# Moving the last gathers and additions of a two-expert routed layer into the attention layer behind it

## The chip, the cores and the metric

One core of a Trainium2 chip runs the whole program in one launch. The metric is the device time of that launch in microseconds (us); the kernel before takes 3738.47 us (median of 3 runs, 3735.68 to 3741.70). The profiled execution that all rows come from took 3736.97 us.

The engines are named as the profile names them: PE (matmuls), DVE (the vector engine), ACT (the scalar engine, here mostly exponentials), POOL (GpSimd) and SP, which here only issues DMAs. Each engine works off its own instructions in order and waits on semaphores for the others.

## The reference

The model keeps one residual tensor x of 8 batches of 512 tokens of 256 numbers and adds eight layers to it, one after the other:

```python
x = x + _L0_xcond_ref(_layernorm(x), ctx_1024, ctx_1024, ...)   # attention, 16 heads
x = x + _L0_ffn_ref(_layernorm(x), ...)
x = x + _L1_xcond_ref(ctx_1024, _layernorm(x), ...)             # windowed attention
x = x + _L1_ffn_ref(_layernorm(x), ...)                         # 16 experts, the two best of each token
x = x + _L2_xcond_ref(_layernorm(x), ctx_1024, ctx_1024, ...)   # attention, 16 heads
x = x + _L2_ffn_ref(_layernorm(x), ...)                         # attention with groups
x = x + _L3_xcond_ref(ctx_1024, _layernorm(x), ...)
x = x + _L3_ffn_ref(_layernorm(x), ...)                         # 8 experts, the best of each token

# _L1_ffn_ref
topk_w, topk_i = jax.lax.top_k(x @ router_weight, 2)
topk_w = softmax(topk_w)
gu = einsum('th,ehf->tef', x, gate_up_proj) + gate_up_proj_bias
act = (up + 1.0) * gate * sigmoid(gate * 1.702)                 # gate, up: clipped halves of gu
out = einsum('tei,eih,te->th', act, down_proj, scores) + scores @ down_proj_bias

# _L2_xcond_ref: q from the normalized x, k and v from the context
scores = einsum('blhe,bshe->bhls', qh, kh) * tau + delta
out = einsum('bhls,bshd->blhd', softmax(scale * scores), vh) @ Wo.T + bo
```

The two layers that meet at the change are L1_ffn (L1f in the code) and L2_xcond (L2x).

## The kernel before

Every layer is a class with one method per engine, and the program of an engine is the methods of the eight layers one after the other. A layer starts when the counter `layer_done` has reached its number. The residual lies in SBUF all the time as X, 128 partitions by 32 token tiles by 256 (4 tiles for each of the 8 batches). Everything else of a layer lies in one arena, whose addresses the next layer uses again.

**L1f** (class TopTwo) normalizes x, picks two experts for each token, scatters the tokens to DRAM (scr_r) in expert order, and works through 80 blocks of 128 rows: POOL fetches a block by indirect DMA (L2102), PE, ACT and DVE compute it, and SP stores the result to DRAM (scr_y, L1905). When all 80 blocks are stored, the results come back to their tokens. POOL issues 64 indirect DMAs of 128 rows of 1 KB (L2119): for each batch 4 for the first expert and 4 for the second, into Y, which has room for two batches. DVE waits for the 8 of a batch and does 8 times X = Y * weight + X (L2233 for the first expert, L2239 for the second). Only then does DVE raise `layer_done`.

**L2x** (class Attention, also used for L0x and, with `grouped`, for L2f) starts with loads by SP (L405, the last of them `wk`), which DVE awaits. DVE computes the statistics of batch 0 (L159), POOL the reciprocal root (L211), DVE the normalized tile (L201), and the same for batch 1. Then DVE raises `ready` behind two memsets of V (L854, L856, L858); ACT waits for `ready` before its first instruction (the copy L763). PE, ACT, POOL and DVE project q, k and v of batches 0 and 1: POOL splits q and k into three bf16 parts (`parts`: L798, L800, L804, four instructions each) and spreads v (`spread_values`: L813). SP writes the parts to DRAM and reads them back stacked by head. PE and DVE then do the maxima of the first eight heads of batch 0 (L558 and L943; L954 and L955 end a group of four heads).

The main loop runs over batches, 16 heads and 4 tiles of 128 keys or queries; one tile is one step. In each step PE does the maxima of a tile two groups of heads ahead (L558, three PSUM banks) and the scores of the tile (L588, two banks), and DVE reduces the maxima (L943). ACT turns each score tile into exponentials (L736) and writes them to PT; PT has room for 8 heads, that is 32 tiles, two groups of four heads. In the second step of each head PE multiplies the exponentials of the group before with v (`values`, L604), one key tile k of its four heads at a time. The first exponential of a group waits until all values of the group two before are done (counter `o_ps`, raised once a group). Between the tiles stand the side tasks of the table SIDE, at fixed (head, step) places: the projections of batch b+2, the transposes and the output of the batch before. DVE does the statistics of batch b+2 in head 0, combines them in head 1 and normalizes in head 2 (L172, L178 to L186, L192). POOL's order in the loop is, for each b: reciprocal root of batch b+2, `spread_values(b + 1)`, `parts(b + 2, "q")`, `parts(b + 2, "k")`.

## Time and profile before

| What | Value |
|---|---|
| Median of 3 runs | 3738.47 us |
| Profiled execution | 3736.97 us |
| Its span | 3735.2 us |
| Busy: PE, DVE, ACT, POOL | 80%, 58%, 44%, 20% of the span |
| Last stage of L1f (first to last POOL gather) | 1548.6 to 1628.9 us |
| L2x, its main loop | about 1710 to 2247 us |

The span is the time from the first to the last recorded instruction; the execution adds 1.77 us to it. The busy shares are averages over eight layers with different limits, so they say little of the place of the change. The stretches around 1548 to 1720 us and the main loop behind them are what has to be read.

### The profile page before, as it was taken

The page shows a single profiled execution, that of the slowest core. Times are in us where ns is not written, and L with a number is a line of the kernel's source. Part 1 is how long each engine was busy: PE and PEld are TensorE (multiplying, and loading weights), DVE is VectorE, ACT ScalarE, POOL GpSimd, SP SyncE. Part 2 cuts the span into 40 slices and gives each one's busy share as a digit, 9 for nine tenths or more (in the row PEclk, how much of TensorE's full clock was granted, in tenths as well). Part 3 has the DMA queues.
Part 4 walks back from the last instruction along what each step waited for, and adds up shares of the span by engine and source line. Part 5 has one row for each costly group of instructions (what it writes and reads, how often), then busy time and mean ns, then how long its engine had stood idle before and what let it go on. Part 6 is the DMA issues. An engine that isn't in the chain of part 4 may idle for free.

```text
span 3735.2 us, 45165 instructions
## 1 busy us (share of the span) xinstructions
PE 3001.6 (80%) x14840; PEld 1577.4 (42%) x14841; DVE 2160.4 (58%) x4708; ACT 1654.0 (44%) x3038; POOL 739.1 (20%) x984
## 2 busy tenths in 40 slices
PE   5999996890976777428999993579999887798998
PEld 2333332440865645213334333424434335665555
DVE  6777775579253645347777754366666644553223
ACT  2766665477221133125666660246656651221221
POOL 3232210000010633453222200122122101003003
PEclk8999998995976599758999996779999997799999
DMA  4323220012012223323322211122222201222113
GB/s 124 92 72 89 75 66 30 0 74 96 15 40 97 84 89 95 90 93 82 97 67 75 85 26 37 51 79 64 82 74 59 61 19 48 90 113 78 40 40 106
DMA packets 179385, 260.68 MB, mean 70 GB/s; under 512 B 26665, under 2 KB 145746, under 8 KB 178546
## 3 DMA queue, kind: packets, MB, share of 16 engines
q1 hardware_dynamic: 165618, 221.37, 19.6%
q0 software_dynamic: 13568, 36.72, 3.2%
q8 instruction: 117, 1.92, 0.2%
q14 instruction: 82, 0.67, 0.1%
HBM read 169.81 MB, written 87.39 MB: 69 GB/s over the span
## 4 chain that ended last, share of the span: by engine, by line
PE 65%; DVE 14%; ACT 8%; issue 5%; POOL 5%; DMA 2%; SPq 1%; DVEq 0%; POOLq 0%; ACTq 0%
PE psB L604 9%; PE psS L588 8%; PE psB L558 6%; PE psS L2463 4%; PE psB L645 3%; DVE arena L943 3%; ACT arena L736 3%; PE psS L1973 2%; DVE arena L1727 2%; PE psB L2484 2%; PE psS L645 2%; PE psS L1221 2%; PE psS L1503 2%; POOL arena L2119 2%; PE psS L558 2%
## 5 line engine op out<-in xcount | busy, mean ns | idle before, releaser
L736 ACT ACTIVATE arena<-psS 128x512 f32<-128x512 f32 x1536 | 874.6, 600 | 583.5 <-PE psS L588 577.0
L943 DVE TENSOR_REDUCE arena<-psB 128x1 f32<-128x512 f32 x1196 | 794.9, 686 | 337.6 <-PE psB L558 328.4
L588 PE MATMUL psS<-arena 103*128 103x512 bf16 x1536 | 590.5, 387 | 33.4 <-ACT arena L736 24.7
L558 PE MATMUL psB<-arena 101*128 101x512 bf16 x1196 | 479.0, 402 | 71.9 <-ACT arena L727 41.9
L604 PE MATMUL psB<-arena 128*32 128x512 f32 x3072 | 415.5, 615 | 4.7 <-ACT arena L736 4.7
L943 DVE TENSOR_REDUCE arena<-psS 128x1 f32<-128x512 f32 x340 | 233.3, 686 | 88.1 <-PE psS L558 85.6
L558 PEld LDWEIGHTS psB<-arena 101*128 101x128 bf16 x1196 | 117.9, 99 | 345.1 <-DVE arena L943 198.7
L588 PEld LDWEIGHTS psS<-arena 103*128 103x128 bf16 x1536 | 150.1, 99 | 225.1 <-ACT arena L736 143.0
L798 POOL TENSOR_TENSOR arena<-arena 128x256 bf16<-128x256 f32 x180 | 112.7, 658 | 625.2 <-ACT arena L773 593.8
L211 POOL TENSOR_TENSOR rstd<-lnA,nhalf 128x4 f32<-128x4 f32 x48 | 48.9, 1018 | 849.8 <-DVE lnA L168 607.6
L2463 PE MATMUL psS<-arena 128*128 x312 | 146.3, 612 | 22.1 <-ACT arena L2561 21.9
L558 PE MATMUL psS<-arena 101*128 101x512 bf16 x340 | 134.7, 396 | 12.6 <-DMA arena<-scr_k 8.9
L1727 DVE TENSOR_REDUCE arena<-arena 128x1 f32<-128x1024 f32 x96 | 116.3, 1214 | 44.8 <-ACT arena L1600 43.9
L2713 DVE TENSOR_TENSOR arena<-arena,psS 128x512 f32<-128x512 f32 x39 | 26.8, 688 | 191.0 <-ACT arena L2569 191.0
L645 PE MATMUL psB<-xnT,arena 128*128 128x512 f32 x168 | 90.6, 666 | 46.1 <-ACT xnT L763 25.3
L604 PEld LDWEIGHTS psB<-arena 128*32 128x32 f32 x3072 | 61.3, 108 | 147.6 <-issue 141.0
L1973 PE MATMUL psS<-arena 128*128 x320 | 92.0, 412 | 31.2 <-issue 30.2
L1570 PE MATMUL psS<-arena 128*128 128x256 f32 x192 | 44.2, 394 | 89.8 <-DVE arena L1794 89.8
L813 POOL TENSOR_TENSOR arena<-arena 128x256 f32<-128x256 f32 x96 | 58.2, 637 | 277.3 <-PE psS L612 182.2
L800 POOL TENSOR_TENSOR arena<-arena 128x256 f32<-128x256 f32 x180 | 112.8, 659 | 0.0
L637 PE MATMUL psB<-ident,xn 128*128 128x128 f32 x64 | 11.5, 310 | 124.0 <-DVE xn L201 122.5
L804 POOL TENSOR_TENSOR arena<-arena 128x256 bf16<-128x256 f32 x180 | 110.4, 645 | 3.5
(526 smaller groups left out, 5263.6 us busy)
## 6 DMA issues: line engine op xcount, KB each, us to landing
scr_q<-arena SPq DMA_DIRECT2D x48, 384.0 KB, 2.9
scr_k<-arena SPq DMA_DIRECT2D x48, 384.0 KB, 4.0
arena<-scr_q SPq DMA_DIRECT2D x96, 192.0 KB, 2.9
arena<-scr_q SPq DMA_DIRECT2D x288, 64.0 KB, 2.8
arena<-scr_k SPq DMA_DIRECT2D x96, 192.0 KB, 3.2
arena<-scr_k SPq DMA_DIRECT2D x288, 64.0 KB, 3.0
scr_y<-arena SPq DMA_DIRECT2D x119, 128.0 KB, 1.7
arena<-in_ctxT SPq DMA_DIRECT2D x16, 512.0 KB, 3.9
```

What stands on the lines that cost most here:

```text
L558: pe.matmul(self.MB[m % len(self.MB)], self.QS[0:MAXROW, h, t * P:(t + 1) * P], self.KS[0:MAXROW, h, :], start=True, stop=True).then_inc(s ...
L588: pe.matmul(psS[:, n % self.NB, :], self.KS[0:self.USED, h, k * P:(k + 1) * P], self.QS[0:self.USED, h, :], start=True, stop=True).then_in ...
L604: ins = pe.matmul(psB[HP * j:HP * j + HP, 2, :], self.V[b % 2][:, k, h * VH:h * VH + HP], self.PT[h % (2 * HJ)][:, k, :], start=(k == 0), ...
L645: ins = pe.matmul(to, w[:, k, r * P:(r + 1) * P], x[:, k, :], start=(k == 0), stop=(k == KD - 1))
L736: a.activation(self.PT[h % (2 * HJ)][:, k, :], psS[:, n % self.NB, :], ACT.Exp).then_inc(self.s_exp, 1)
L798: q.tensor_tensor(to[1][:, k, c], f32[:, k, c], to[0][:, k, c], ALU.subtract)
L800: ins = q.tensor_tensor(f32[:, k, c], f32[:, k, c], to[0][:, k, c], ALU.subtract)
L804: ins = q.tensor_tensor(to[2][:, k, c], f32[:, k, c], to[1][:, k, c], ALU.subtract)
L943: v.tensor_reduce(self.nm[:, t, h:h + 1], self.MB[m % len(self.MB)], AXX, ALU.max, negate=True).then_inc(self.a_max, 1)
L1727: return v.tensor_reduce(self.mc[:, col, i:i + 1], src, AXX, ALU.max, apply_absolute_value=True)
L1973: ins = pe.matmul(psS[:, q % 2, 0:2 * I1], self.xgT[q % 2][:, k * P:(k + 1) * P], self.gu[:, bass.ds(e * KD + k, 1), :].rearrange("p a f - ...
L2463: ins = pe.matmul(self.banks(i)[:, c, :], self.xgT[i % 2][:, k * P:(k + 1) * P], w[:, bass.ds(e * KD + (KD + k), 1), :].rearrange("p a f - ...
```

## The change

The 64 gathers and the 64 additions leave the end of L1f. They become two methods of TopTwo, `gather(q, b)` and `add(v, b, c, t)`, that L2x calls (it gets L1f as `prior`). L1f's DVE now raises `layer_done` when all 80 blocks are stored, and L1f's POOL waits for that.

In L2x, POOL gathers batch 0 first, then does the reciprocal root of batch 0, gathers batch 1 and does the root of batch 1. Batches 2 and 3 are gathered behind the first projections, and batch b+4 in pass b of the loop, between the parts of q and those of k. DVE adds batch 0 ahead of its statistics, batch 1 ahead of its own, batch 2 right ahead of the main loop, and batch b+3 in pass b, one addition at the start of each of the heads 8 to 15. Y, the weights and the row numbers of L1f move to the end of the arena, where L2x now leaves room: the exponentials of all three Attention layers get a ring of 24 tiles in place of 32. `place` works out ahead which tile each exponential takes, and how many of the `values` steps must be done before. `o_ps` now counts each `values` step (four a group), and the exponentials of steps 0 and 2 of each head wait for it.

```diff
+            RING = 6 * T
...
-                self.PT = [g([P, T, S]) for _ in range(2 * HJ)]
+                self.ring = g([P, self.RING, S])
...
+            def place(self):
+
+                free, self.slot, self.freed = [(k, 0) for k in range(self.RING)], {}, {}
+                for c in range(B * HT):
+                    for j in range(HJ):
+                        for k in range(T):
+                            self.slot[c, j, k], self.freed[c, j, k] = free.pop(0)
+                            if k == 1 and c:
+                                free += [(self.slot[c - 1, h, j], (c - 1) * T + j + 1) for h in range(HJ)]
...
-                if k == T - 1:
-                    ins.then_inc(self.o_ps, 1)
+                ins.then_inc(self.o_ps, 1)
...
-                if k == 0 and h % HJ == 0:
-                    c = b * HT + h // HJ
-                    if c >= 2:
-                        a.wait_ge(self.o_ps, self.base["o_ps"] + c - 1)
+                at = b * HT + h // HJ, h % HJ, k
+                if k == 0 or k == 2:
+                    last = max(self.freed[at], self.freed[at[0], at[1], k + 1])
+                    if last:
+                        a.wait_ge(self.o_ps, self.base["o_ps"] + last)
                 a.wait_ge(self.s_ps, self.base["s_ps"] + n + 1)
-                a.activation(self.PT[h % (2 * HJ)][:, k, :], psS[:, n % self.NB, :], ACT.Exp).then_inc(self.s_exp, 1)
+                a.activation(self.ring[:, self.slot[at], :], psS[:, n % self.NB, :], ACT.Exp).then_inc(self.s_exp, 1)
...
                 if not self.grouped:
-                    self.norm.gpsimd(q, 0)
-                    self.norm.gpsimd(q, 1)
+                    for b in range(2):
+                        if self.prior:
+                            self.prior.gather(q, b)
+                        self.norm.gpsimd(q, b)
...
+                if self.prior:
+                    for b in (2, 3):
+                        self.prior.gather(q, b)
                 for b in range(B - 2):
...
                     parts(b + 2, "q")
+                    if self.prior and b + 4 < B:
+                        self.prior.gather(q, b + 4)
                     parts(b + 2, "k")
...
+                    self.added(v, 0)
                     self.norm.stats(v, ch, 0)
...
                     ch.link(v.memset(self.V[0], 0.0))
+                    self.added(v, 1)
                     self.norm.stats(v, ch, 1)
...
+                self.added(v, 2)
                 late = []
                 for b in range(B + 1):
                     for n in range(H):
...
+                        if self.prior and b + 3 < B and n >= H // 2:
+                            self.prior.add(v, b + 3, (n - H // 2) // T, n % T)
...
+            def added(self, v, b):
+
+                if self.prior:
+                    for c in range(2):
+                        for t in range(T):
+                            self.prior.add(v, b, c, t)
+                    v.wait_ge(self.prior.x_up, B + b + 1)
...
+                q.wait_ge(layer_done, self.index + 1)
+
+            def gather(self, q, b):
+
+                if b >= 2:
+                    q.wait_ge(self.x_up, B + b - 1)
+                for c in range(2):
+                    for t in range(T):
+                        n = b * T + t
+                        q.indirect_dma_start(self.Y[b % 2][:, c, t, :], None, scr_y,
+                                             bass.IndirectOffsetOnAxis(ap=self.row[c][:, n:n + 1], axis=0)
+                                             ).then_inc(self.gath[b % 2], 16)
...
-                for b in range(B):
-                    v.wait_ge(self.gath[b % 2], 16 * 2 * T * (b // 2 + 1))
...
-                v.wait_ge(self.x_up, 2 * B)
+                v.wait_ge(self.x_up, B)
+                for u in range(2):
+                    v.wait_ge(self.y_out[u], 16 * NT // 2)
                 v.sem_inc(layer_done, 1)
```

How the instructions stand on the engines. POOL before, from the last fetches of L1f (L2102) over its 64 gathers (L2119) into L2x (L211 the two roots, L798 to L804 the parts of q, L813 the values of batch 0):

```order
L2102 DMA arena<-scr_r,arena 128x256 x80
L2119 DMA arena<-scr_y,arena 128x256 x64
L211 TENSOR_TENSOR rstd<-lnA,nhalf 128x4 x2
L798 TENSOR_TENSOR arena<-arena 128x256 x4
L800 TENSOR_TENSOR arena<-arena 128x256 x4
L804 TENSOR_TENSOR arena<-arena 128x256 x4
L813 TENSOR_TENSOR arena<-arena 128x16x16 x4
```

The same place now, and the entry of the main loop, where L2163 is the gather, L814 to L820 are the parts of q or k and L829 is the spreading of the values:

```order
L2143 DMA arena<-scr_r,arena 128x256 x80
L2163 DMA arena<-scr_y,arena 128x256 x8
L211 TENSOR_TENSOR rstd<-lnA,nhalf 128x4
L2163 DMA arena<-scr_y,arena 128x256 x8
L211 TENSOR_TENSOR rstd<-lnA,nhalf 128x4
L814 TENSOR_TENSOR arena<-arena 128x256 x4
...
L829 TENSOR_TENSOR arena<-arena 128x16x16 x4
L2163 DMA arena<-scr_y,arena 128x256 x16
L211 TENSOR_TENSOR rstd<-lnA,nhalf 128x4
L814 TENSOR_TENSOR arena<-arena 128x256 x4
L816 TENSOR_TENSOR arena<-arena 128x256 x4
L820 TENSOR_TENSOR arena<-arena 128x256 x4
L2163 DMA arena<-scr_y,arena 128x256 x8
L814 TENSOR_TENSOR arena<-arena 128x256 x4
```

Eight gathers now stand ahead of each of the first two roots, sixteen behind the values of batch 1 and ahead of the root of batch 2, and eight between the parts of q and of k in each of the first four passes.

DVE before, at the start of L2x, from the last additions of L1f (L2239) to the memset behind the statistics of batch 1:

```order
L2239 SCALAR_TENSOR_TENSOR X<-arena,X 128x256 x4
L159 BN_STATS bst<-X 128x6 x4
...
L201 TENSOR_SCALAR xn<-X,lnA,rstd 128x256 x4
L854 MEMSET arena 128x1148
L159 BN_STATS bst<-X 128x6 x4
...
L168 SCALAR_TENSOR_TENSOR lnA<-lnA 128x4
L856 MEMSET arena 128x1148
```

And now (L2174 is the addition, L878 and L881 are the memsets):

```order
L2174 SCALAR_TENSOR_TENSOR X<-arena,X 128x256 x8
L159 BN_STATS bst<-X 128x6 x4
...
L201 TENSOR_SCALAR xn<-X,lnA,rstd 128x256 x4
L878 MEMSET arena 128x1148
L2174 SCALAR_TENSOR_TENSOR X<-arena,X 128x256 x8
L159 BN_STATS bst<-X 128x6 x4
...
L168 SCALAR_TENSOR_TENSOR lnA<-lnA 128x4
L881 MEMSET arena 128x1148
```

Eight additions stand ahead of each of the two statistics; the second eight, with their wait for the gathers of batch 1, stand ahead of what raises `ready`.

DVE now at the entry of the main loop and in heads 8 and 9 of the first pass (L981 is the reduction of the maxima, L172 the statistics, L992 and L993 end a group of heads):

```order
L992 CAST arena<-arena 128x4x4
L993 TENSOR_TENSOR arena<-arena 128x4x4
L2174 SCALAR_TENSOR_TENSOR X<-arena,X 128x256 x8
L981 TENSOR_REDUCE arena<-psS 128x1
L172 BN_STATS bst<-X 128x6
...
L993 TENSOR_TENSOR arena<-arena 128x4x4
L2174 SCALAR_TENSOR_TENSOR X<-arena,X 128x256
L981 TENSOR_REDUCE arena<-psS 128x1
L981 TENSOR_REDUCE arena<-psB 128x1 x2
L981 TENSOR_REDUCE arena<-psS 128x1
L2174 SCALAR_TENSOR_TENSOR X<-arena,X 128x256
L981 TENSOR_REDUCE arena<-psB 128x1 x2
```

Before, the rows are the same without those of L2174.

## Rows read from the trace of the kernel before

**Rows 1.** The page, its first line: the span.

```profile
span 3735.2 us, 45165 instructions
```

**Rows 2.** Stretches: start and end, length, busy us by engine, clock, DMA.

```profile
core 0: us, PE busy (x) PEld busy (x) DVE busy (x) ACT busy (x) POOL busy (x), PEclk, DMA share, GB/s
1550.00:1635.00 85.00, 0.00 (x0) 0.00 (x0) 26.71 (x64) 0.00 (x0) 60.96 (x63) 0.50 0.34 99
1844.00:1911.00 67.00, 64.84 (x347) 25.50 (x346) 49.37 (x95) 44.98 (x84) 17.86 (x29) 1.00 0.28 77
1710.00:2247.00 537.00, 513.77 (x2731) 200.24 (x2731) 373.99 (x709) 355.69 (x663) 107.13 (x174) 0.99 0.25 70
```

**Rows 3.** Timeline, L1f's end to L2x: start, us, engine, instruction [idle before <-releaser].

```profile
1548.58 0.94 POOL L2119 DMA_INDIRECT arena<-scr_y,arena  x1 [21.81 <-DMA scr_y<-arena]
...
1560.10 1.67 DVE L2233 SCALAR_TENSOR_TENSOR X<-arena,X 128x256 f32<-128x256 f32 x4 [17.72 <-DMA arena<-scr_y,arena]
1561.09 1.11 POOL L2119 DMA_INDIRECT arena<-scr_y,arena  x1 [0.30 <-issue]
...
1628.90 0.95 POOL L2119 DMA_INDIRECT arena<-scr_y,arena  x1 [0.30 <-issue]
1631.66 1.67 DVE L2233 SCALAR_TENSOR_TENSOR X<-arena,X 128x256 f32<-128x256 f32 x4 [6.85 <-DMA arena<-scr_y,arena]
1633.37 1.67 DVE L2239 SCALAR_TENSOR_TENSOR X<-arena,X 128x256 f32<-128x256 f32 x4
...
1639.88 1.41 DVE L159 BATCH_NORM_STATS2 bst<-X 128x6 f32<-128x256 f32 x4 [4.83 <-DMA arena<-in_L2x_wk]
...
1642.28 1.09 POOL L211 TENSOR_TENSOR rstd<-lnA,nhalf 128x4 f32<-128x4 f32 x1 [12.43 <-DVE lnA L168]
...
1643.48 1.38 DVE L201 TENSOR_SCALAR xn<-X,lnA,rstd 128x256 f32<-128x256 f32 x4
...
1645.05 1.01 DVE L854 MEMSET arena<- 128x1148 f32 x1 [0.19 <-issue]
...
1646.10 1.41 DVE L159 BATCH_NORM_STATS2 bst<-X 128x6 f32<-128x256 f32 x4
...
1650.03 0.58 ACT L763 COPY xnT<-psB 128x512 f32<-128x512 f32 x1 [104.10 <-DVE arena L858]
```

**Rows 4.** Line 2119, the gathers: duration, and time to landing.

```profile
L2119 POOL DMA_INDIRECT arena<-scr_y,arena x64: 944/947/1152, 1548.6 to 1628.9; - x64
...
DMA to landing us min/median/max: 2.7/2.7/3.1
```

**Rows 5.** Timeline of POOL, entry of the main loop and first pass.

```profile
1695.67 2.42 POOL L813 TENSOR_TENSOR arena<-arena 128x256 f32<-128x256 f32 x4
...
1745.57 2.42 POOL L804 TENSOR_TENSOR arena<-arena 128x256 bf16<-128x256 f32 x4
1756.85 2.42 POOL L798 TENSOR_TENSOR arena<-arena 128x256 bf16<-128x256 f32 x4 [8.87 <-ACT arena L773]
...
1761.72 2.42 POOL L804 TENSOR_TENSOR arena<-arena 128x256 bf16<-128x256 f32 x4
1781.26 1.01 POOL L211 TENSOR_TENSOR rstd<-lnA,nhalf 128x4 f32<-128x4 f32 x1 [17.12 <-DVE lnA L186]
```

**Rows 6.** Timelines of DVE, then PE, entry of the main loop.

```profile
1706.75 0.17 DVE L955 TENSOR_TENSOR arena<-arena 128x16 bf16<-128x16 f32 x1
1710.60 0.69 DVE L943 TENSOR_REDUCE arena<-psS 128x1 f32<-128x512 f32 x1 [3.68 <-PE psS L558]
...
1721.21 0.41 DVE L192 TENSOR_SCALAR xn<-X,lnA,rstd 128x256 f32<-128x256 f32 x1
...
1721.76 1.09 PE L637 MATMUL psB<-ident,xn 128*128 128x128 f32 x4 [0.72 <-DVE xn L192]
```

**Rows 7.** Groups in 1710 to 2247 us: busy, mean ns, idle before and its releasers.

```profile
L736 ACT ACTIVATE arena<-psS 128x512 f32<-128x512 f32 x512 | 290.4, 601 | 176.7 <-PE psS L588 175.1
...
L558 PE MATMUL psB<-arena 101*128 101x512 bf16 x320 | 123.6, 386 | 2.3 <-DVE arena L943 2.2
```

More of the change, by code:

```diff
@@ L1866, in __init__ @@
                 self.cap = [g([P, B * T], U32) for _ in range(2)]
-                self.row = [g([P, B * T], U32) for _ in range(2)]
                 self.nt, self.end, self.one16 = (g([P, E1]) for _ in range(3))
@@ L2783, in sort @@
                     v.tensor_copy(self.te, self.tef).then_inc(self.slot_ok, 1)
-        layers = [Attention("L0x", 0, 0, False), QuantFFN("L0f", 1), Windowed("L1x", 2, 0), TopTwo("L1f", 3),
-                  Attention("L2x", 4, 1, False), Attention("L2f", 5, 2, True), Windowed("L3x", 6, 1), TopOne("L3f", 7)]
+        first, quant, near = Attention("L0x", 0, 0, False), QuantFFN("L0f", 1), Windowed("L1x", 2, 0)
+        routed = TopTwo("L1f", 3)
+        layers = [first, quant, near, routed, Attention("L2x", 4, 1, False, prior=routed), Attention("L2f", 5, 2, True), Windowed("L3x", 6, 1), TopOne("L3f", 7)]
         block = ctx.enter_context(nc.Block())
```

67 lines of the change are left out of this document (34 added, 33 removed).

## The prediction, made before the changed kernel was timed

> **What bounds the kernel now.** I read three views in this order: the busy times by stretch, the timeline between L1f and L2x, and the groups of the main loop. The stretch from 1550 to 1635 us is the one to see first [rows 2]: PE and ACT have no instruction in it, DVE is busy 26.71 of 85 us, POOL 60.96. So 85 us of the span [rows 1] hold only L1f's gathers and additions. The timeline says which of the two sets the pace [rows 3]: the first gather starts at 1548.58, the last at 1628.90, 64 in all, so 80.32 us / 63 = 1.275 us from one to the next. One is busy 0.947 us as a rule [rows 4], the rest is a fixed 0.30 us of issue and, in each batch of eight, some 0.2 us for gathers that meet an addition (1.11 us instead of 0.95). DVE waits 6.85 us for the last batch's data and then needs 3.38 us (1631.66 to 1635.04) for its eight additions. POOL's issue is the bound of this stage, and the stage ends the layer.
>
> The main loop, by contrast, is PE's: 513.77 of 537 us busy, at a clock of 0.99 of the full 2.4 GHz, and 64.84 of 67 in one of its stretches [rows 2]. ACT stands idle 175.1 us there, waiting for PE's scores; PE waits for DVE's reductions only 2.2 us in the larger of its two groups of maxima [rows 7]. DVE is busy 49.37 and POOL 17.86 of those 67 us. So work of DVE and POOL that goes into the loop has cover, and work ahead of the loop has not.
>
> **The change part by part.** *What goes.* All stays as it is up to 1548.58, when the last block is stored. From there L2x starts, instead of after 1635.04. What is late next is batch 0 of the gathers: SP's loads end 4.8 us after the start of a layer (DVE waits 4.83 us for them [rows 3]), the gathers need longer. The first addition can start as before at 1560.10, its eight take 3.38 us, and the statistics of batch 0 follow at about 1563.5; one more hop of a semaphore from DVE to POOL at 0.2 us (as the 0.19 us of issue ahead of the memset L854) makes it 1563.7. Before they began at 1639.88. Term one: -76.2 us.
>
> *The second batch of gathers, ahead of `ready`.* From here I count in the times of before. POOL finishes the root of batch 0 at 1642.28 + 1.09 = 1643.37. Only now can it issue the gathers of batch 1, from 1643.57: the eighth starts 7 x 1.253 us later at 1652.34 (1.253 without the meetings: 0.95 + 0.30), lands 2.76 us later (1628.90 to 1631.66), and DVE adds from 1655.1 to 1658.5. Before, the statistics of batch 1 began at 1646.10. Behind DVE's wait stand those statistics, the memsets and `ready`, and behind `ready` all of ACT: its first copy came straight after, at 1650.03, after 104.10 us idle. PE's projections wait for that copy, POOL's parts for ACT, SP for POOL. Nothing here has slack. Term two: +12.4 us.
>
> The Trainium skill (SBUF — State Buffer, "SBUF: two separate sides") says that GpSimd cannot write a DMA's descriptors while DVE runs an operation in a two-port mode, which it names for copies and, under "Who interferes with whom", tensor_scalar. The normalization (1.38 us) and perhaps the memset (1.01 us) run just as batch 1 is gathered [rows 3]; if they shut POOL out in full, term two would be 2.4 us larger. The additions, which the page does not count as such, stretched two gathers by about 0.2 us in all, so the rows show that some meeting costs a little; I keep it out of the sum.
>
> *The third batch, ahead of the loop.* POOL ends the values of batch 1 at 1695.67 + 2.42 = 1698.1, now 12.4 later at 1710.5. Sixteen gathers follow; those of batch 2 are issued by 1720.5 and have landed at 1710.7 + 8.77 + 2.76 = 1722.3. DVE, at the end of its first maxima (1706.75, now 1719.3), waits for them and adds until 1725.7. Its first reduction of the loop, which waited 3.68 us for PE, would have come at 1710.60 + 12.4 = 1723.0. So DVE enters 2.7 us late. It has little idle time until the last part of the normalization at 1721.21, for which PE waits 0.72 us [rows 6], so I pass on nearly all of it. Term three: +2.3 us. The gathers of batch 3 end at 1730.6 on POOL; the root of batch 2, queued behind them, is wanted about 1732, so it is not late.
>
> *Gathers in the loop.* Four times eight, 10.0 us of POOL each. In the first pass POOL ended the parts of q at 1747.99 and waited until 1756.85 for k; the gathers fill this gap and 1.2 us more. The parts of k then end at 1765.3 instead of 1764.1, and the next instruction on POOL came at 1781.26 [rows 5]. Nobody sees it: 0. Without that cover it would be 10 us a pass, four passes. Each batch of them also waits, with the parts of k queued behind, for additions that DVE did a pass earlier; the transfers (1 MB a pass) lie beside a DMA load of 0.25 to 0.28 [rows 2].
>
> *Additions in the loop.* Five passes of eight, each 0.42 us (1.67 us for four). DVE is idle about 17 of 67 us and the three banks of maxima let it lag two tiles of about 1.05 us (537 us over 512 tiles). The cost lies between 0 and 40 x 0.42 = 16.8 us. Where an addition falls beside the outputs and the end of a group, DVE runs without a gap for some us, so not all vanish; nearest is the row in which PE waits 2.2 us for DVE over the whole loop, and I take 2.5 us. Term four: +2.5 us.
>
> *The ring.* By the order of PE's instructions, the `values` step that frees a tile stands 7 to 10 tiles ahead of the scores whose exponential takes it. The exponential waits for those scores anyway, and PE works in order; so the new waits, 244 in each attention layer, are always met already. What is left is the issue of a wait, which ACT does while it idles for PE. From below I bound it at -0.5 us (a group's first exponential no longer waits for a whole group), from above by 0.19 us of issue on each of some 30 tiles a layer where PE waits for ACT: three layers, 17 us. I take 0, as ACT's 175.1 us of idle are the nearest row. L0x and L2f change by this alone.
>
> *Sum.* -76.2 + 12.4 + 2.3 + 2.5 = -59.0 us. The profiled execution took 3736.97 us (its span and 1.77 us around it); less 59.0 it is 3678.0. It stood 1.5 us below the median of the runs, so I forecast 3679.5 us.
>
> **The rivals.** (a) *The additions are not hidden*: DVE's backlog in heads 8 to 15 reaches PE through the banks. For it: two-tile slack is all there is, and an end of a group with a head's output fills DVE. Against: 17 us idle of 67. Then term four is 16.8 instead of 2.5, and the time 3694.
>
> (b) *The gathers of the prologue slow down*, because they meet DVE's work and SP's reads of the stacks. For it: the gathers in L1f's end ran almost alone, 1.11 us instead of 0.95 where they met an addition, and 2.7 to 3.1 us to landing. Against: only batches 1 and 2 count, 16 gathers. At 0.2 us more each and 1 us at landing twice it costs 5 us: 3685.
>
> (c) *The gain is not there because the prologue just waits elsewhere*: the gathers in the loop hold up the parts of k, SP writes them late, and each of the four passes loses its 10 us, while the roots behind them hold up the normalization. That gives 40 us back, 3720. Against it stands the gap of 17.12 us behind the parts of k [rows 5].
>
> (d) *Slower: the ring couples ACT to PE.* If exponentials do wait for `values` steps just ahead of them, PE's two score banks stay full and PE stops too. There are 244 waits a layer, 732 in all; it turns the change slower from 59.0 / 732 = 0.08 us a wait, and at one tile of 1.05 us on one wait in five it costs 154 us, 3833. Against it: the distance of 7 to 10 tiles. Only if the order on PE is not the order of completion does it happen.
>
> **How the numbers follow.** Forecast 0.72, (a) 0.10, (b) 0.10, (c) 0.04, (d) 0.04. The forecast's own range is 3673 to 3686: the runs before lie 6 us apart, and the clock of PE after a shorter idle stretch can go either way. The range that holds 8 in 10 takes in (a): 3672 to 3695. A measurement here tells 0.2%, some 7.5 us, from no change. Faster than that are the forecast, (a), (b) and half of (c), whose loss may be larger: 0.94; within: the other half of (c), 0.02; slower: (d), 0.04.
>
> **What would show it.** The first addition still comes near 1560, the first statistics near 1563.7, PE's first transposes near 1568.7 (1643.48 + 1.38 - 76.2); ACT's first copy comes at about 1586; the main loop starts about 61.5 us earlier (its first reduction at 1710.60 - 76.2 + 12.4 + 2.7 = 1649.5); PE's waits for DVE in the loop grow by a few us at most, and the loop stays near 537 us; ACT shows no idle time that ends by a `values` step, and L0x and L2f keep their length. I am wrong if the loop grows by over 10 us, if gathers of the prologue take over 1.5 us apiece, or if POOL's parts of k come so late that SP's writes of the next batch wait for them.

## The result, and the profile after

| | Before | After |
|---|---|---|
| Median | 3737.07 us (4 runs, 3735.26 to 3741.70) | 3697.68 us (4 runs, 3694.90 to 3704.50) |
| Ratio after to before, 95% interval | | 0.9900 (0.9887 to 0.9914) |
| Span of the profiled execution | 3735.2 us | 3693.1 us |

The change gains 39.4 us. The prediction was a gain of 59, so the time lies 18.2 us above the forecast and 2.7 us above its range. The direction and the main term were right; the question is where a third of the gain went.

The text names the engines in full and the rows by their short names: TensorE (PE), VectorE (DVE), ScalarE (ACT), GpSimd (POOL) and SyncE (SP). A line number is that of the kernel in question, so the cast of the loop is L954 before and L992 after.

I read the profile after by GpSimd's roots (L211), one for each batch, because every part of the chain passes through them. The distance from root to root shows in which step time is lost. Stretches of L2x in the kernel after (start and end, length, busy us by engine, granted clock, DMA share and GB/s):

```profile
1570.48:1589.30 18.82, 1.94 (x8) 1.57 (x8) 9.16 (x32) 0.00 (x0) 8.81 (x10) 0.50 0.20 56
1589.30:1663.88 74.58, 51.43 (x131) 19.84 (x132) 54.83 (x92) 29.45 (x36) 46.37 (x61) 0.68 0.49 122
1663.88:1732.63 68.75, 64.14 (x309) 22.90 (x310) 54.71 (x100) 45.02 (x83) 23.57 (x33) 0.92 0.32 81
1804.04:1875.38 71.34, 67.45 (x358) 27.00 (x357) 57.29 (x106) 46.34 (x86) 26.19 (x38) 1.00 0.34 90
1946.71:2016.23 69.52, 67.11 (x358) 27.13 (x357) 55.07 (x106) 46.18 (x86) 18.44 (x29) 1.00 0.28 78
```

The second to the fourth of these in the kernel before, same columns:

```profile
1648.49:1717.39 68.90, 50.69 (x131) 20.70 (x132) 50.97 (x84) 29.48 (x37) 30.65 (x45) 0.72 0.34 93
1717.39:1781.26 63.87, 61.25 (x309) 22.75 (x309) 47.94 (x92) 44.72 (x83) 15.43 (x25) 0.97 0.31 80
1850.47:1919.67 69.20, 67.04 (x358) 27.06 (x357) 50.60 (x98) 46.15 (x86) 17.86 (x29) 1.00 0.29 78
```

Every stretch has grown: 74.58 against 68.90 us at the loop's entry, 68.75 against 63.87 in the first pass, then 71.34 against 69.20. The last row after, a pass with additions and no gathers, is back at 69.52.

Each kernel was later profiled a second time, unchanged. The two pairs give this budget (after less before, us):

| Step | Predicted | Pair 1 | Pair 2 |
|---|---|---|---|
| start of the program to the first gather | 0 | +2.78 | +0.03 |
| first gather to the root of batch 0 | -76.2 | -74.58 | -75.06 |
| root of batch 0 to root of batch 1 | +12.4 | +12.61 | +12.76 |
| root 1 to root 2 (entry of the loop) | +2.3 | +5.68 | +4.84 |
| root 2 to root 7 (five passes) | +2.5 | +11.65 | +11.37 |
| root 7 to the first root of L2f | 0 | +1.50 | +0.72 |
| L2f, to the first root of L3x | 0 | -0.99 | +9.11 |
| from there to the end | 0 | -0.7 | -1.4 |
| Sum | -59.0 | -42.1 | -37.6 |

The rows from the first gather to L2f repeat within 0.9 us; the ends scatter. The mean of the two sums, -39.9, fits the medians.

**The start of L2x.** Timeline of the kernel after (start, us, engine, instruction, [idle before <-releaser]), which answers [rows 3]:

```profile
1551.36 0.95 POOL L2163 DMA_INDIRECT arena<-scr_y,arena  x1 [21.41 <-DVEq L2289]
...
1560.11 0.94 POOL L2163 DMA_INDIRECT arena<-scr_y,arena  x1 [0.30 <-issue]
1564.67 3.38 DVE L2174 SCALAR_TENSOR_TENSOR X<-arena,X 128x256 f32<-128x256 f32 x8 [19.08 <-DMA arena<-scr_y,arena]
1568.09 1.40 DVE L159 BATCH_NORM_STATS2 bst<-X 128x6 f32<-128x256 f32 x4
1570.48 1.09 POOL L211 TENSOR_TENSOR rstd<-lnA,nhalf 128x4 f32<-128x4 f32 x1 [9.43 <-DVE lnA L168]
1571.72 1.01 POOL L2163 DMA_INDIRECT arena<-scr_y,arena  x1 [0.15 <-issue]
...
1580.62 0.95 POOL L2163 DMA_INDIRECT arena<-scr_y,arena  x1 [0.30 <-issue]
1583.48 3.38 DVE L2174 SCALAR_TENSOR_TENSOR X<-arena,X 128x256 f32<-128x256 f32 x8 [9.14 <-DMA arena<-scr_y,arena]
1590.83 0.58 ACT L779 COPY xnT<-psB 128x512 f32<-128x512 f32 x1 [42.30 <-DVE arena L883]
```

Batch 0 lands 4.56 us after its eighth gather was issued (4.13 in the second profile), not 2.76 as in [rows 3]. Batch 1 lands in 2.86, and VectorE waits 9.14 us for it with all of L2x behind.

**The entry of the loop.** A stretch and then a timeline of the kernel after:

```profile
1646.90:1653.89 6.99, 2.10 (x6) 0.71 (x7) 0.00 (x0) 0.79 (x2) 5.47 (x6) 0.50 1.10 182
```

```profile
1638.06 1.01 POOL L2163 DMA_INDIRECT arena<-scr_y,arena  x1 [0.16 <-issue]
...
1646.62 0.18 DVE L993 TENSOR_TENSOR arena<-arena 128x16 bf16<-128x16 f32 x1
1646.90 0.95 POOL L2163 DMA_INDIRECT arena<-scr_y,arena  x1 [0.32 <-issue]
...
1653.89 3.38 DVE L2174 SCALAR_TENSOR_TENSOR X<-arena,X 128x256 f32<-128x256 f32 x8 [7.10 <-DMA arena<-scr_y,arena]
1657.31 0.69 DVE L981 TENSOR_REDUCE arena<-psS 128x1 f32<-128x512 f32 x1
```

The eighth gather of batch 2 is issued at 1646.90 and its batch is there 6.99 us later. In these 7 us VectorE does nothing, and the DMA engines are busy all the time (share 1.10) with the stacks that the loop needs first.

**A pass of the loop.** Timeline of the kernel after around the third group of heads, GpSimd, VectorE, TensorE:

```profile
1844.53 0.95 POOL L2163 DMA_INDIRECT arena<-scr_y,arena  x1 [0.30 <-issue]
1845.50 2.41 POOL L814 TENSOR_TENSOR arena<-arena 128x256 bf16<-128x256 f32 x4
1847.88 2.40 POOL L816 TENSOR_TENSOR arena<-arena 128x256 f32<-128x256 f32 x4
1850.36 2.63 POOL L820 TENSOR_TENSOR arena<-arena 128x256 bf16<-128x256 f32 x4
...
1846.27 4.05 DVE L992 CAST arena<-arena 128x16 bf16<-128x16 f32 x1
1850.35 0.17 DVE L993 TENSOR_TENSOR arena<-arena 128x16 bf16<-128x16 f32 x1
...
1851.97 0.39 PE L574 MATMUL psB<-arena 101*128 101x512 bf16 x1 [0.91 <-DVE arena L981]
1853.16 0.39 PE L574 MATMUL psS<-arena 101*128 101x512 bf16 x1 [0.59 <-DVE arena L981]
```

The same place in the kernel before:

```profile
1891.21 2.42 POOL L798 TENSOR_TENSOR arena<-arena 128x256 bf16<-128x256 f32 x4 [9.89 <-ACT arena L773]
...
1892.45 0.61 DVE L954 CAST arena<-arena 128x16 bf16<-128x16 f32 x1
```

This is the largest loss. A cast of 128 by 16 numbers (in `negated`) that takes 0.61 us before takes 4.05 after. It ends at 1850.32, when GpSimd's eight subtractions of the parts of k (L814, L816) are through and GpSimd waits for them ahead of L820. The maxima's reductions queue behind the cast, and TensorE waits for them. In the first four passes there is one such instruction each (4.14, 4.11, 4.05 and 4.04 us), at the same place in both profiles. In the first pass it is the subtraction L993, begun in the first of GpSimd's eight, and it ends with the seventh, 0.55 us ahead of the end of the row.

Groups of the loop in the kernel after, 1656 to 2207 us, which answer the last of [rows 7] (busy, mean ns, idle before and its releaser):

```profile
L574 PE MATMUL psB<-arena 101*128 101x512 bf16 x318 | 124.0, 390 | 4.9 <-DVE arena L981 4.9
...
L574 PE MATMUL psS<-arena 101*128 101x512 bf16 x159 | 62.3, 392 | 6.4 <-DVE arena L981 6.4
```

The smaller of the two groups in the kernel before, 1710 to 2247 us:

```profile
L558 PE MATMUL psS<-arena 101*128 101x512 bf16 x160 | 61.9, 387 | 6.0 <-DMA arena<-scr_k 4.6 <-DVE arena L943 1.4
```

TensorE's wait for VectorE in the larger group grew from 2.2 to 4.9 us, and in the smaller one from 1.4 to 6.4. Of the 184.9 us of idle time ahead of ScalarE's exponentials 184.1 end with TensorE's scores, and none with a `values` step.

### The profile page after: what moved, and what is told of

Same layout as the page of the kernel before. It is cut to its first block, busy times and chain, and to the rows that moved or that the text cites. A ratio compares the mean times of both kernels' runs of the same rounds, so it can differ in the third digit from the quotient of the medians.

```text
span 3693.1 us, 45811 instructions
## 1 busy us (share of the span) xinstructions
PE 3005.1 (81%) x14840; PEld 1578.2 (43%) x14841; DVE 2176.9 (59%) x4708; ACT 1654.8 (45%) x3038; POOL 741.5 (20%) x984
## 4 chain that ended last, share of the span: by engine, by line
PE 65%; DVE 14%; ACT 9%; issue 5%; POOL 4%; DMA 2%; SPq 1%; ACTq 0%; DVEq 0%; POOLq 0%
PE psB L620 9%; PE psS L604 8%; PE psB L574 6%; PE psS L2508 4%; PE psB L660 3%; ACT arena L752 3%; DVE arena L981 3%; PE psS L2014 2%; DVE arena L1765 2%; PE psB L2529 2%; PE psS L1259 2%; PE psS L660 2%; PE psS L1541 2%; PE psS L574 1%; ACT arena L789 1%
## 5 line engine op out<-in xcount | busy, mean ns | idle before, releaser
L981 DVE TENSOR_REDUCE arena<-psB 128x1 f32<-128x512 f32 x1196 | 794.1, 685 | 320.7 <-PE psB L574 311.3
L981 DVE TENSOR_REDUCE arena<-psS 128x1 f32<-128x512 f32 x340 | 232.9, 685 | 79.9 <-PE psS L574 77.4
L814 POOL TENSOR_TENSOR arena<-arena 128x256 bf16<-128x256 f32 x180 | 112.5, 657 | 583.6 <-ACT arena L789 552.1
L211 POOL TENSOR_TENSOR rstd<-lnA,nhalf 128x4 f32<-128x4 f32 x48 | 49.1, 1022 | 841.8 <-DVE lnA L168 605.0
L816 POOL TENSOR_TENSOR arena<-arena 128x256 f32<-128x256 f32 x180 | 114.0, 664 | 0.0
L829 POOL TENSOR_TENSOR arena<-arena 128x256 f32<-128x256 f32 x96 | 58.1, 637 | 277.4 <-PE psS L628 182.2
L820 POOL TENSOR_TENSOR arena<-arena 128x256 bf16<-128x256 f32 x180 | 112.1, 654 | 3.5
L2143 POOL DMA_INDIRECT arena<-scr_r,arena x80 | 75.9, 948 | 137.7 <-PE psB L2005 130.6
```

The source lines that it names most:

```text
L814: q.tensor_tensor(to[1][:, k, c], f32[:, k, c], to[0][:, k, c], ALU.subtract)
L816: ins = q.tensor_tensor(f32[:, k, c], f32[:, k, c], to[0][:, k, c], ALU.subtract)
L820: ins = q.tensor_tensor(to[2][:, k, c], f32[:, k, c], to[1][:, k, c], ALU.subtract)
L981: v.tensor_reduce(self.nm[:, t, h:h + 1], self.MB[m % len(self.MB)], AXX, ALU.max, negate=True).then_inc(self.a_max, 1)
```

## The experiments

The first four runs share the kernel before at 3735.27 us (7 runs, 3727.49 to 3745.04), the next four 3738.08 (12 runs), the last four 3739.08 (13 runs). The third column is the profiled time from the first gather to the first root of L2f: the stage that the change is about. It reads 692.7 and 692.0 us in the two profiles after, 735.8 and 737.4 before. Where a stage is called shorter or longer, it is against the first, 692.7. The intervals of the ratios are some 8 us to either side, and the kernel after was timed in another session than these, so differences of a few us between medians say little; I read the stages.

| Kernel | Median; ratio to before (95%) | Stage |
|---|---|---|
| gathers behind the parts of k | 3694.21; 0.9881 (0.9860 to 0.9902) | 682.8 |
| no waits on the ring | 3685.65; 0.9859 (0.9839 to 0.9879) | 683.6 |
| batches 2 and 3 apart | 3694.08; 0.9886 (0.9867 to 0.9905) | 682.3 |
| no additions in the loop | 3701.30; 0.9907 (0.9888 to 0.9926) | 685.3 |
| gathers 0 and 1 first | 3694.39; 0.9877 (0.9856 to 0.9898) | 683.4 |
| ring alone | 3751.23; 1.0035 (1.0024 to 1.0045) | 739.4 |
| one more wait in the parts | 3692.94; 0.9873 (0.9855 to 0.9892) | 684.5 |
| four edits together | 3665.15; 0.9806 (0.9787 to 0.9824) | 664.1 |
| loads behind the gathers | 3712.22; 0.9925 (0.9906 to 0.9945) | 697.1 |
| ring alone, no waits | 3737.15; 0.9996 (0.9985 to 1.0008) | 736.8 |

My theory was that three things eat the gain: the parts of k that now start right behind the gathers, the waits of the ring, and the gathers that land late among other transfers. The rival was that the additions themselves push TensorE, as rival (a) has it.

**1. Gathers of the loop behind the parts of k.**

```diff
                     parts(b + 2, "q")
+                    parts(b + 2, "k")
                     if self.prior and b + 4 < B:
                         self.prior.gather(q, b + 4)
-                    parts(b + 2, "k")
```

> The changed kernel, but in the loop POOL gathers batch b+4 behind the parts of k instead of ahead of them: the same gathers, additions and waits. Theory P (a small DVE instruction at the end of a group of heads is shut out for 4 us by POOL's parts of k, because the gathers have pushed these under it): the cast and subtraction behind the third group of heads fall from 4.1 us to at most 0.6, passes 1 to 3 of L2x, from root to root on POOL, fall from 71.4 to 69.5 us, the jump of 6.1 us in the first pass goes, and the time falls by about 11 us from 3697.7 to 3687. Rival G (the gathers themselves cost: their descriptors or transfers disturb the loop wherever they stand): the passes stay at 71.4 us, the time at 3698.

The same place as above in this kernel:

```profile
1836.26 2.41 POOL L814 TENSOR_TENSOR arena<-arena 128x256 bf16<-128x256 f32 x4 [9.64 <-ACT arena L789]
...
1837.45 0.66 DVE L992 CAST arena<-arena 128x16 bf16<-128x16 f32 x1
```

The cast starts 1.19 us behind the parts of k, as it did before the change (1.24), and no cast is longer than 0.7 us any more; the passes are 62.93 and then 69.51 four times, with all additions and gathers in them. The stage is 9.9 us shorter. So the place of the parts of k costs the 10 us, and neither the gathers nor the additions as such. The median is only 3.5 us lower: L2f took 826.3 us from its first root to L3x's, against 813.4 and 820.6 in the two profiles after.

**2. No waits on the ring.**

```diff
-                if k == 0 or k == 2:
-                    last = max(self.freed[at], self.freed[at[0], at[1], k + 1])
-                    if last:
-                        a.wait_ge(self.o_ps, self.base["o_ps"] + last)
```

> The changed kernel without the exponentials' waits for the values steps (in all three Attention layers); PE's order alone keeps the ring safe, as the scores that each exponential waits for stand behind those steps. Theory W (the waits are always met but each costs ACT about 0.06 us where PE waits for ACT): PE's waits for exponentials in L0x fall from 15.7 us in 44 places to 11.4 us or less in at most 28, a pass from 69.5 to 69.2 us or less, 2.4 us a layer, so the time falls by 5 to 7 us to about 3692. Rival: the 2.8 us by which all stages ahead of L2x had shifted are drift between runs; then a pass of L0x stays at 69.5 us and the time at 3698.

TensorE's order alone keeps the tiles safe, so nothing else changes. The passes of L0x fall from 69.51 to 69.17 us, below the 69.21 before, and so do the loop's passes from the second on. Of the four long operations only the first is left (4.14 us), and why is not shown. The other three casts start 0.65 to 0.71 us behind GpSimd's row, hardly earlier than in the kernel after (0.71 to 0.77), yet take 0.61 to 0.63 us. One of them:

```profile
1839.39 2.41 POOL L810 TENSOR_TENSOR arena<-arena 128x256 bf16<-128x256 f32 x4
...
1840.11 0.61 DVE L988 CAST arena<-arena 128x16 bf16<-128x16 f32 x1
```

The gain of 12 us is therefore two effects: the waits of the ring, and three casts that for an unknown reason were not held up.

**3. Batches 2 and 3 apart.** Batch 2 is gathered behind the first values, batch 3 in the first pass:

```diff
                     spread_values(b)
-                if self.prior:
-                    for b in (2, 3):
-                        self.prior.gather(q, b)
+                    if self.prior and b == 0:
+                        self.prior.gather(q, 2)
                 for b in range(B - 2):
...
+                    if self.prior and b == 0:
+                        self.prior.gather(q, 3)
```

> The changed kernel, but POOL gathers batch 2 right behind the values of batch 0, and batch 3 in the first pass of the loop behind the root of batch 2. Theory D (at the entry of the loop the gathers and SP's reads of the stacks fill the DMA engines, so the gathers of batch 2 need 7.0 us to land instead of 2.8, and the stacks 5 to 6 instead of 3): the gathers of batch 2 land within 3.5 us, DVE's additions ahead of the loop wait for nothing, the first reduction of the loop comes 4 to 5 us earlier against the values of batch 1, and the time falls by about 5 us to 3693. Rival: the DVE additions themselves or POOL's issue set the entry: under 2 us gained, or lost again because the parts of q and k of batch 1 come 1.7 us later.

VectorE begins batch 2 without a wait, and root 1 to root 2 takes 68.58 us, as before the change (68.90): the cost of the entry is the late landing. The first pass has no long cast (62.83), three later ones have (4.05 us each).

**4. No additions in the loop.** The additions of batches 3 to 7 are left out:

```diff
-                        if self.prior and b + 3 < B and n >= H // 2:
-                            self.prior.add(v, b + 3, (n - H // 2) // T, n % T)
+                        if self.prior and b + 3 < B and n == H - 1:
+                            v.wait_ge(self.prior.gath[(b + 3) % 2], 16 * 2 * T * ((b + 3) // 2 + 1))
+                            v.sem_inc(self.prior.x_up, 1)
```

> The changed kernel without the 40 additions of batches 3 to 7 in the loop (their part of the result is left out; the gathers and their waits stay). Theory P (the loop's loss is the shut-out by the parts of k; the additions are hidden): passes 1 to 3 stay within 0.5 us of 71.4 us, pass 4 at 69.5, and the time within 2 us of 3697.7. Rival A (the additions push PE through the banks of maxima): passes 1 to 3 fall to 69.5 us and the time to about 3688.

I had expected the passes to keep their 71.4 us. They fell to 69.51 from the second on, with one long cast (4.11 us) in the first. That looks like the rival, but experiment 1 has the same 69.51 with all additions in place. So what the additions change is when the cast comes, and not whether their work fits: left out, the cast starts 1.16 us behind L814's start instead of 0.77, and takes 0.70 us.

**5. Gathers of batches 0 and 1 first.**

```diff
-                    for b in range(2):
-                        if self.prior:
+                    if self.prior:
+                        for b in range(2):
                             self.prior.gather(q, b)
+                    for b in range(2):
                         self.norm.gpsimd(q, b)
```

> Both gathers of batches 0 and 1 are issued ahead of the first root, in place of one batch ahead of each root. Theory H (the wait for the second batch is a wait for its issue, which stands behind the root of batch 0 on GpSimd): the first root of L2x stays at 1570 us, because the first eight gathers keep their place, and the distance between the two roots falls from 18.8 us to about 10 (6.2 before, and 3.4 for the eight additions), so that the loop starts some 9 us earlier and the whole comes to about 3689 us. Rival D (the second batch waits for the DMA queues, which still bring the weights of L2x in): the landing of both batches stretches, the first root moves to 1573 or later, the distance stays above 14 us, and the whole stays at 3694 to 3698.

The two roots are 9.58 us apart instead of 18.82, and the first comes 19.96 us after the first gather instead of 19.12. So term two was a wait for issue, and it is avoidable. The stage is 9.3 us shorter; three casts of 4.05 us stay. The median is only 3.3 us lower.

**6. The ring alone.** Gathers and additions at the end of L1f, as before the change:

```diff
-Attention("L2x", 4, 1, False, prior=routed)
+Attention("L2x", 4, 1, False)
...
-                q.wait_ge(layer_done, self.index + 1)
+                for b in range(B):
+                    self.gather(q, b)
```

> Only the ring of 24 tiles: the last gathers and additions stand at the end of L1f again, as in the kernel before. Theory W (ScalarE's finer waits on the ring cost TensorE some 0.3 us a pass in each of the three attention layers): the passes of L0x and of L2x are 69.5 us instead of 69.2, with no DVE cast over 1 us, and the whole is 3739 to 3745, 4 to 8 us above the kernel before. Rival (the ring costs nothing by itself; the 69.5 came from other shifts in the changed kernel): passes of 69.2 us and a time within 2 us of the kernel before.

The ring makes the kernel 13.1 us slower (9.0 to 16.8), more than I expected. The passes are 69.51 in both layers, with no long cast. L2f took 828.0 us from its first root to L3x's in this profile, against 814.4 and 811.5 before.

**7. One more wait in the parts.**

```diff
+                    if self.prior:
+                        self.gaps += 1
+                        ins.then_inc(self.gap, 1)
+                        q.wait_ge(self.gap, self.gaps)
                     for k, c in cuts:
                         ins = q.tensor_tensor(f32[:, k, c], f32[:, k, c], to[0][:, k, c], ALU.subtract)
```

> The changed kernel with one more semaphore wait on GpSimd, in L2x alone: behind the first four subtractions of each part (L814) it waits for them to end before the next four (L816), as it already does between the second and the third four. Theory L (VectorE's small cast is shut out for as long as GpSimd runs its subtractions back to back, eight of them, until GpSimd itself waits): the casts that took 4.05 to 4.14 us take at most 1.7 us, and the passes 1 to 3 of the loop come to 69.5 to 70.3 us instead of 71.34, the whole to about 3692. Rival T (the cast is held for a fixed time or by the gathers' transfers, not by the row of subtractions): casts over 3.5 us stay, and passes of 71.3 us.

Timeline of this kernel at the place shown above:

```profile
1841.03 2.42 POOL L815 TENSOR_TENSOR arena<-arena 128x256 bf16<-128x256 f32 x4
1843.52 2.64 POOL L821 TENSOR_TENSOR arena<-arena 128x256 f32<-128x256 f32 x4
...
1841.80 1.68 DVE L997 CAST arena<-arena 128x16 bf16<-128x16 f32 x1
```

The cast again starts 0.77 us behind GpSimd, but now it ends at 1843.48, at the new pause. The four long operations take 1.79 (the subtraction of the first pass), 1.73, 1.68 and 1.68 us, the passes 63.80 and then 69.51 four times, as far as theory L had it. The casts are shut out until GpSimd's row of subtractions has a pause, and 2.4 us less of it is enough to hide it.

**8. Four edits together** (1, 2, 3 and 5).

> Four edits together: the waits of the ring left out, gathers of batches 0 and 1 ahead of both roots, gathers of batch 2 behind the first spread of values and those of batch 3 in the first pass, and from batch 4 on the gathers behind the parts of k. If the four costs found so far (waits of the ring, issue of the second batch, crowding at the loop's entry, the cast held by the parts of k) add up, the stage up to the end of L2x is 27 us shorter than in the changed kernel (2.5 + 2.5 + 9 + 6 + 7), and the whole 3668 to 3675 with the ring's share of L2f. Rival: they overlap or one only moves on to the next (the loop's entry waits for parts of k instead), and the whole is 3680 or more.

Two of its stretches, from root 0 to root 1 and a pass:

```profile
1567.41:1576.99 9.58, 1.94 (x8) 1.57 (x8) 8.21 (x27) 0.00 (x0) 1.05 (x1) 0.50 0.06 15
...
1846.89:1916.05 69.16, 66.98 (x358) 27.07 (x357) 54.94 (x106) 46.15 (x86) 26.10 (x38) 1.00 0.34 93
```

The stage is 28.6 us shorter than after, where the expectation had 27. That is less than the four single gains of 9.9, 9.1, 10.4 and 9.3 us added up, as each of these edits alone also did away with long operations of the loop, one to four of them. The median is 3665.15 us (3663.43 to 3670.03), 73 us below the kernel before and 32.5 below the changed one: the best version here.

**9. Loads of L2x behind the first gathers.**

```diff
                 sp.wait_ge(layer_done, self.index)
+                if self.prior:
+                    sp.wait_ge(self.prior.gath[0], 16 * 2 * T)
```

> The changed kernel, in which SyncE starts the loads of L2x (weights, ctxT) only when the first eight gathers have landed. Theory C (the gathers of batch 0 land 4.56 us after the eighth is issued, and not 2.76, because these loads share the DMA engines with them): the gap between the eighth gather and the first addition comes to 2.7 to 3.0 us, the statistics of batch 0 come 1.6 to 1.9 us earlier in relation to the first gather, and the whole is 0 to 2 us shorter than the changed kernel, unless the loads, now 14 us later, hold up TensorE's first matmuls. Rival G (the gathers are slow by themselves, as the rows they fetch have only just been written): the gap stays at 4.3 us or more.

The eighth gather is issued at 1560.08, and SyncE, which waits for all eight, starts its first load at 1562.93: 2.85 us, as theory C says. So the loads stretch the first batch's landing by 1.3 to 1.7 us. But VectorE also waits for the loads, and now for them last:

```profile
1567.74 3.38 DVE L2176 SCALAR_TENSOR_TENSOR X<-arena,X 128x256 f32<-128x256 f32 x8 [22.29 <-DMA arena<-in_L2x_wk]
```

The additions come 3.1 us later than in the kernel after. I had overlooked this wait. The median is 14.5 us higher, of which the stage has 4.4; L2f may have the rest or part of it (826.8 us in this profile), and why was not told apart.

**10. The ring alone, without its waits** (edits 2 and 6).

> The kernel with the ring alone (gathers and additions at the end of L1f, as before), in which the exponentials wait for no slot of the ring. Theory W (the waits make up what the ring costs in the attention passes, and the rest of the 13 us is TensorE's granted clock in L2f): passes of 69.15 to 69.2 us in L0x and L2x, L2f's main part between 728 and 742 us by its clock, the whole 3733 to 3745. Rival (the place of the 24 tiles or of the small constants in the arena costs by itself): passes of 69.5 us also without the waits.

The time is that of the kernel before, and the passes are 69.15. So the place of the tiles is free, and the 14.1 us between 6 and 10 come with the waits. How a wait that is always met costs anything shows in ScalarE's and TensorE's timelines at one place of a pass of L0x, first with the waits, then without:

```profile
239.82 1.20 ACT L752 ACTIVATE arena<-psS 128x512 f32<-128x512 f32 x2 [0.61 <-PE psS L604]
242.64 0.60 ACT L752 ACTIVATE arena<-psS 128x512 f32<-128x512 f32 x1 [1.17 <-PE psS L604]
...
245.12 0.39 PE L604 MATMUL psS<-arena 103*128 103x512 bf16 x1 [0.38 <-ACT arena L752]
```

```profile
238.12 1.26 ACT L748 ACTIVATE arena<-psS 128x512 f32<-128x512 f32 x2 [0.55 <-PE psS L604]
240.94 0.60 ACT L748 ACTIVATE arena<-psS 128x512 f32<-128x512 f32 x1 [1.10 <-PE psS L604]
...
243.41 0.39 PE L604 MATMUL psS<-arena 103*128 103x512 bf16 x1 [0.32 <-ACT arena L748]
```

Both exponentials start 0.06 to 0.07 us later behind the end of their scores, and TensorE's wait for ScalarE is longer by the same 0.06. Over four passes of L0x, TensorE's idle time ahead of its scores is 7.4 us with the waits and 6.5 without:

```profile
L604 PE MATMUL psS<-arena 103*128 103x512 bf16 x257 | 98.0, 381 | 7.4 <-ACT arena L752 7.4
```

```profile
L604 PE MATMUL psS<-arena 103*128 103x512 bf16 x257 | 98.0, 381 | 6.5 <-ACT arena L748 5.1
```

That is 0.23 of the 0.36 us by which a pass differs; the rest was not located. Over eight passes in each of three layers 0.36 us would make some 8 us, an estimate, as L2f's passes were not measured by themselves. The other 6 us of the 14.1 are not told apart: between the two profiles L2f differs by 8.6 us (828.0 and 819.4), but the part behind it, which has no ring, also by 4.0.

**11 and 12. Both kernels profiled again, unchanged.**

> The kernel before, unchanged, profiled a second time, for the stretch of L2f between its last root and the first root of L3x: 728.0 us in the first profile, at a granted clock of 0.94 in its last 148 us. If the differences there between the kernels come from the edits, it shows 728 us within 1 again; if they come from where the clock happens to fall in an execution, it may show anything between 727 and 742, with a clock of 0.90 to 0.94 in the last part.

> The changed kernel, unchanged, profiled a second time. The steps up to the end of L2x should repeat within some tenths of a microsecond (two roots 18.8 us apart, then 74.6, passes of 71.3 with four DVE casts of 4.05 to 4.14 us and a last pass of 69.5). For L2f the same question as for the kernel before: 727.0 us again if the edits decide it, up to 742 if the clock of the execution does.

The loop of the kernel after repeats to 0.1 us in its passes, casts included. L2f does not: its main part, from its last root to L3x, is 728.0 and 723.0 us before, 727.0 and 734.7 after. The same stretch of the kernel after in the first profile and then in the second, its second 5 us and then the last part of L2f:

```profile
2912.12:2917.12 5.00, 5.00 (x53) 2.40 (x45) 3.13 (x6) 3.09 (x8) 0.00 (x0) 1.00 0.14 30
2907.12:3057.41 150.29, 123.44 (x916) 54.29 (x914) 75.55 (x153) 78.81 (x157) 2.43 (x5) 0.93 0.13 34
```

```profile
2912.93:2917.93 5.00, 5.00 (x28) 2.09 (x26) 2.04 (x4) 2.01 (x4) 0.00 (x0) 0.50 0.14 28
2907.93:3062.70 154.77, 127.20 (x916) 56.40 (x914) 75.63 (x153) 79.15 (x157) 2.42 (x4) 0.90 0.12 34
```

The same instructions run once at 2.4 and once at 1.2 GHz. In the 5 us ahead TensorE was busy 2.94 us in both profiles; within them the clock fell in the second (0.82 granted) and not in the first (1.00). So L2f carries up to 8 us that belong to an execution and not to an edit, and single totals hide gains of this size in the stage. Whether the edits also shift how often it falls stays open: with the ring's waits L2f took 813 to 828 us, without them 818 to 820, before 811 and 814.

## Why the prediction missed, by its own steps

**Term one (-76.2): nearly right.** It came to -74.6 and -75.1. What was late next was the first batch's gathers, as said, but their landing was taken from [rows 3], ahead of any load of L2x; beside SyncE's loads it took 4.13 to 4.56 us.

**Term two (+12.4): right**, 12.6 and 12.8. The Trainium skill's rule that was weighed there (SBUF — State Buffer, "SBUF: two separate sides": GpSimd cannot write descriptors while VectorE holds the shared ports) did not show: of the eight gathers of batch 1 the first, beside the normalization, took 1.01 us, the second, beside the memset, 0.97, and the other six 0.95 to 0.96.

**Term three (+2.3): right place, wrong size**, 5.7 and 4.8. The 2.76 us to landing again came from a quiet stretch; with the DMA engines full it was 6.99. Rival (b) named this, and priced it at 1 us a batch.

**Gathers in the loop (0): the step that failed.** Its arithmetic for GpSimd holds: the gap is filled, the roots behind are on time, and rival (c), late parts of k, did not happen. But the parts of k used to start when ScalarE released them, 1.24 us ahead of VectorE's cast in every pass. Behind the gathers they start when GpSimd is free, and the cast (in the first pass the subtraction behind it) falls 0.08 to 0.77 us behind their start, where it is shut out for 4 us. The loop grew by 12 to 13 us in all, over the 10 that the prediction gave as a sign of being wrong. Experiments 1 and 7 show it from two sides; by experiment 7, whose five passes cost 1.1 us over before, it is some 10.5 of the 11.65 us. "Nobody sees it" had looked at who waits for the result of an instruction, not at what runs beside it. By experiment 2 the place is not all: there three casts as near the start of the row were not held, and what else must come together stays open. A rule of the Trainium skill bears on this place (SBUF — State Buffer, "Who interferes with whom"): casts can contend with GpSimd operations when they run in a two-port mode, operations with two inputs in SBUF contend with GpSimd operations that read SBUF, and whoever issues first gets the shared ports "for the whole instruction". The trace agrees that the two get in each other's way (0.61 against 4.05 us); that the ports are the reason is the Trainium skill's account and was not tested by itself. The trace differs in how long it lasts: the cast stood still not for one instruction of 0.6 us but for the rest of a row of eight, until the pause, and the measurement decides.

**Additions in the loop (+2.5): over-sized.** They cost nothing by themselves: 69.51 us in a pass with additions and gathers (experiment 1), the same as a pass of L0x with neither. Rival (a) falls with them.

**The ring (0): wrong.** The prediction saw that the waits are always met and that what is left is their issue, and bounded it at 17 us over three layers; it then took 0, by ScalarE's idle time. That idle time is the wrong cover, since ScalarE is idle just because it waits for scores that it must answer at once. The issue costs 0.06 us where TensorE waits for ScalarE: 0.30 us a pass against the kernel before, some 7 us in all by estimate (24 passes), and 13.1 measured in the ring alone, part of which may be L2f's clock. Rival (d) supposed waits that are not met, which no trace shows; but it was right that ScalarE passes its delay on to TensorE.

In all, the stage came out 15.9 and 13.6 us longer than predicted in the two pairs: some 10 for the cast, 2.5 to 3.4 for the entry, 1.1 to 1.6 for the first landing, 2 to 3 for the ring's waits and the layer's end, less the 2.5 allowed for additions. The rest of the miss, 1.1 us in the first pair and 7.7 in the second, lies outside the stage, where the ring adds in L0x and L2f and the clock scatters.

## What to carry to other kernels

When work is put ahead of other work on GpSimd, look at what its later instructions now run beside: a small VectorE operation on the critical path stood still here for as long as GpSimd ran a row of operations without a pause. Put free work behind such a row, not ahead of it, take landing times from a stretch with the load that the new place has, and leave out a wait that program order already gives where another engine waits for every tile.

## What the runs showed of the hardware that was not expected

- A cast of 0.61 us took 4.03 to 4.12 us beside a row of eight back-to-back GpSimd subtractions of 0.6 us each, and 1.68 to 1.73 us beside a row of four; a VectorE subtraction of 0.56 us took 4.12 to 4.14 and 1.79. Begun 1.0 to 1.9 us behind the start of the row, these two operations always took 0.7 us or less. Begun 0.08 to 0.79 us behind the start of a row of eight, they took 4 us in twenty cases and 0.6 to 1.2 us in five (three of them without the ring's waits). Those held up that began in the first subtraction of a row ended with the last but one, those that began in the second ended with the last, at the pause. The distance alone does not decide: begun 0.71 us behind, a cast took 4.11 us in the kernel after and 0.61 in the one without the waits. What does was not found.
- A semaphore wait that was already met delayed the exponential behind it by 0.06 us.
- Gathers of 128 KB landed 2.7 to 3.1 us after issue in quiet stretches, 4.1 to 4.6 beside 14 loads, and 7.0 with the DMA engines full.
